# First quad's projections computed in two steps in separate PSUM banks, its half-precision rows written before they are read back

**Trace summary.** The page is one execution under the profiler, slowest core; times in us unless marked ns, Lnnn a source line. Parts: engine busy times, 40 slices in busy tenths (PEclk is TensorE's granted clock), DMA queues, the critical chain, the costliest instruction groups (busy, mean ns, idle before and its releaser), DMA issues.

```text
span 1828.4 us, 59342 instructions
## 1 busy us (share of the span) xinstructions
PE 1734.7 (95%) x18454; PEld 1332.4 (73%) x18454; DVE 1520.8 (83%) x6052; ACT 1089.8 (60%) x2657; POOL 920.8 (50%) x1448
## 2 busy tenths in 40 slices
PE   5999999999999999999999978999999999999976
PEld 3666666766666666666666657888888888888854
DVE  5799999999999999999999887877777768888865
ACT  2566656566666656565665544555555567777764
POOL 2355555555555555555555446960000027777776
PEclk9999999999999999999999998999999999999998
DMA  6766676777776777666666533555555569888875
GB/s 185 208 188 184 178 218 197 201 210 195 200 210 189 210 199 201 200 179 194 184 184 186 151 92 128 152 152 160 163 161 159 160 197 270 271 262 265 255 216 175
DMA packets 260059, 351.42 MB, mean 192 GB/s; under 512 B 35107, under 2 KB 226980, under 8 KB 251556
## 3 DMA queue, kind: packets, MB, share of 16 engines
q1 hardware_dynamic: 235172, 280.49, 52.7%
q0 software_dynamic: 24576, 67.14, 12.7%
HBM read 196.50 MB, written 150.99 MB: 190 GB/s over the span
## 4 chain that ended last, share of the span: by engine, by line
PE 75%; POOL 12%; issue 6%; DVE 3%; DMA 2%; ACT 1%; SPq 0%; DVEq 0%; POOLq 0%; ACTq 0%
PE b L1141 41%; PE ps_s L1141 22%; POOL q_room L615 12%; PE b L1219 3%; PE ps_s L1309 2%; PE b L1183 2%; DVE neg_max L816 2%; PE b L1205 1%; PE ps_s L1214 1%; PE b L1210 1%; DMA q_room<-expert_out,out_row 1%; ACT xn_t L630 1%; DMA halves<-qk_lo 0%; ACT qk_hi L685 0%; DMA halves<-qk_hi 0%
## 5 line engine op out<-in xcount | busy, mean ns | idle before, releaser
L615 POOL DMA_INDIRECT q_room<-expert_out,out_row x256 | 252.9, 988 | 344.2 <-DMA expert_out<-k_room 266.4
L533 POOL TENSOR_TENSOR mv<-ve,minus_half 128x1 f32<-128x1 f32 x256 | 142.7, 558 | 411.5 <-DVE ve L786 411.5
L1141 PE MATMUL ps_s<-xn_t,v_room 128*128 128x128 f32 x2304 | 311.2, 279 | 28.7 <-ACT xn_t L630 20.0
L1141 PEld LDWEIGHTS ps_s<-xn_t,v_room 128*128 128x128 f32 x2304 | 282.3, 193 | 39.7 <-ACT xn_t L630 23.5
L816 DVE TENSOR_REDUCE neg_max<-ps_s 128x8 f32<-128x1024 f32 x256 | 300.2, 1214 | 5.9 <-PE ps_s L1141 5.9
L642 ACT ACTIVATE probs<-ps_s 128x1024 f32<-128x1024 f32 x256 | 248.1, 1021 | 71.0 <-PE ps_s L1141 71.0
L546 POOL DMA_INDIRECT expert_in<-xn,slot_int x256 | 259.0, 1012 | 45.2 <-issue 44.9
L711 ACT ACTIVATE xn_t<-ps_s 128x128 f32<-128x128 f32 x288 | 79.8, 277 | 168.7 <-PE ps_s L1141 168.5
L1074 DVE COPY v_room<-eg_sb 128x512 f32 x288 | 126.4, 439 | 38.9 <-PE ps_s L1141 32.7
L630 ACT ACTIVATE k_room<-b 128x256 f32<-128x256 f32 x288 | 110.4, 383 | 67.0 <-PE b L1141 62.3
L1141 PE MATMUL b<-xn_t,gu_sb 128*128 128x256 f32 x512 | 128.3, 396 | 22.4 <-DVE v_room L1121 22.3
(11 more groups left out here) (164 smaller groups left out, 3937.8 us busy)
## 6 DMA issues: line engine op xcount, KB each, us to landing
x_sb<-expert_in SPq DMA_DIRECT2D x288, 128.0 KB, 2.5
expert_out<-k_room SPq DMA_DIRECT2D x288, 128.0 KB
k_room<-halves SPq DMA_DIRECT2D x128, 256.0 KB, 4.1
q_room<-halves SPq DMA_DIRECT2D x128, 256.0 KB, 3.8
halves<-qk_hi SPq DMA_DIRECT2D x192, 128.0 KB
x_sb<-in_x SPq DMA_DIRECT2D x128, 128.0 KB, 3.3
c_t<-in_ctx_t SPq DMA_DIRECT2D x32, 512.0 KB, 4.4
halves<-qk_lo SPq DMA_DIRECT2D x128, 128.0 KB
```

The lines of the kernel that those rows point to most:

```text
L533: g.tensor_tensor(target[b.slot][:, 2:3], source[b.slot][:], minus_half[:], ALU.pow).then_inc(done, 1)
L615: g.indirect_dma_start(dst[i.slot8], None, ys_dram[part][:, :], bass.IndirectOffsetOnAxis(ap=out_row[:, column:column + 1], axis=0)).then_ ...
L1141: return t.matmul(dst, left, right, start=first, stop=last, skip_group_check=shared)
```

**Old kernel.**

- median of 3 runs: 1830.18 us (1829.24 to 1832.24)
- profiled execution: 1830.19 us, span 1828.4 us
- PE busy: 1734.7 us (95%)
- DVE busy: 1520.8 us (83%)
- ACT busy: 1089.8 us (60%)
- POOL busy: 920.8 us (50%)
- chain that ended last, by engine: PE 75%, POOL 12%, issue 6%, DVE 3%, DMA 2%

**Task.**

```python
x = x + xattn(layernorm(x), ctx, ctx)   # softmax(q k^T / 4) v, then @ wo_w.T + wo_b
h = layernorm(x)
x = x + h + mlp_shared(h) + sum_of_top2(gates * experts(h))
...
wq = (q @ wq_w.T + wq_b).reshape(b, t, H, DH)
wk = (k @ wk_w.T + wk_b).reshape(b, t, H, DH)
scores = jnp.einsum('bthd,bshd->bhts', wq, wk) / jnp.sqrt(jnp.float32(DH))
```

**Patch.** Job 0 stays in step 2; jobs 1, 2 and 3 are all computed in step 3, and the first quad's four jobs use the four banks of `ps_s` (the scores' tile, not yet in use) in place of b4. Steps 4 and 5 have no job; from step 6 on all is as before. SyncE handles job 0 in its step 3, and in step 4 it writes the halves of jobs 1, 2 and 3, then reads back 1 and 2, loads batch 8's x, and reads back 3. Batch 3's x and the Q weights are sent earlier at the start. ScalarE runs one small copy ahead of its first wait on VectorE.

```diff
+    def projections_at(i):
+        if i.number < 6:
+            return [Batch(0, n, BATCHES, 8) for n in {2: (0,), 3: (1, 2, 3)}.get(i.number, ())]
+        return [i.before(2)] if i.before(2).exists() else []
...
-        ps_proj = b4[:, :]
+        def ps_proj(job):
+            return ps_s[:, job.slot4, :] if job.number < 4 else b4[:, :]
...
-            for b in (1, 2):
+            for b in (1, 2, 3):
                 load_x(Batch(0, b, BATCHES))
             sp.dma_start(qk_bias[:, 0:2], wk_b).then_inc(wk_in, 16)
-            sp.dma_start(wv_sb[:], chunked(wv_t)).then_inc(wv_in, 16)
             sp.dma_start(wq_sb[:], chunked(wq_t)).then_inc(wq_in, 16)
             sp.dma_start(qk_bias[:, 2:4], wq_b).then_inc(wq_in, 16)
+            sp.dma_start(wv_sb[:], chunked(wv_t)).then_inc(wv_in, 16)
...
-                if n.exists():
-                    after(sp, S["x_res_done"], n.before(8))
-                    after(sp, S["xn_done"], n.before(8))
-                    load_x(n)
+                if n.exists() and n.number not in (3, 8):
+                    load_x_when_free(n)
...
-                if job.exists():
-                    keep_halves(job)
+                if i.number == 4:
+                    first_jobs = [Batch(0, k, BATCHES, 8) for k in range(4)]
+                    for k in (1, 2, 3):
+                        write_halves(first_jobs[k])
+                    for k in (1, 2):
+                        read_halves(first_jobs[k])
+                    load_x_when_free(Batch(0, 8, BATCHES, 8))
+                    read_halves(first_jobs[3])
+                elif job.exists() and job.number in (0, *range(4, BATCHES)):
+                    write_halves(job)
+                    read_halves(job)
...
+            act.wait_ge(consts, 1)
+            copy(spare_act[:], minus_half[:])
             act.wait_ge(setup_v, 1)
...
-                if job.exists():
+                for job in projections_at(i):
...
+                    if s.number == 0:
+                        pe.wait_ge(S["lo_done"], 4)
...
-                    after(pe, S["lo_done"], job.before(1))
+                    if job.number > 4:
+                        after(pe, S["lo_done"], job.before(1))
```

More of the change, by code:

```diff
@@ L214, in two @@
             return [sb(f"{name}{n}", shape, dt) for n in range(2)]
+        spare_act = sb("spare_act", [P, 1])
         spare_pool, spare_dve = two("spare_pool", [P, 1]), two("spare_dve", [P, 1])
@@ L375, in load_x, with load_x_when_free @@
                 sp.dma_start(x_sb[n.slot8][:], rows(x, n)).then_inc(x_in[n.slot8], 16)
+            def load_x_when_free(n):
+                after(sp, S["x_res_done"], n.before(8))
+                after(sp, S["xn_done"], n.before(8))
+                load_x(n)
             def load_ctx(q):
@@ L394, in _, with write_halves @@
                 sp.dma_start(dst, src).then_inc(w_in, 16)
-            def keep_halves(job):
+            def write_halves(job):
                 kind, q = job.slot4, quad_of(job)
-                room, stacked, group = halves_dram[q.slot, kind], (k_t, q_t)[kind // 2][q.slot], 64 * (kind % 2)
+                room = halves_dram[q.slot, kind]
                 after(sp, S["lo_done"], job)
-                writes = ((0, qk_hi), (1, qk_lo), (2, qk_hi))[:3 if kind < 2 else 2]
-                for block, half in writes:
+                for block, half in ((0, qk_hi), (1, qk_lo), (2, qk_hi))[:3 if kind < 2 else 2]:
                     if kind == 0 and block == 2:
@@ L405, in keep_halves, with read_halves @@
                     sp.dma_start(room[block], half[kind][:]).then_inc(halves_out[kind], 16)
-                after(sp, halves_out[kind], q, 16 * len(writes))
+            def read_halves(job):
+                kind, q = job.slot4, quad_of(job)
+                room, stacked, group = halves_dram[q.slot, kind], (k_t, q_t)[kind // 2][q.slot], 64 * (kind % 2)
+                after(sp, halves_out[kind], q, 48 if kind < 2 else 32)
                 for n, block in enumerate((0, 1) if kind < 2 else (0, 0)):
@@ L630, in copy @@
                 return a.activation(dst, src, ACT.Copy)
+            act.wait_ge(consts, 1)
+            copy(spare_act[:], minus_half[:])
             act.wait_ge(setup_v, 1)
             def step(i):
-                job, b, s, o = i.before(2), i.before(3), i.before(LEAD), i.before(LEAD + 1)
+                b, s, o = i.before(3), i.before(LEAD), i.before(LEAD + 1)
                 w, p = i.before(LEAD + 2), i.before(LEAD + 3)
@@ L676, in step @@
                                  ACT.Exp, scale=-1.0).then_inc(S["gate_exp"], 1)
-                if job.exists():
+                for job in projections_at(i):
                     kind = job.slot4
-                    if isinstance(job.number, int) and job.number == 0:
+                    if job.number == 0:
                         act.wait_ge(wk_in, 32)
-                    if isinstance(job.number, int) and job.number == 2:
+                    if job.number == 2:
                         act.wait_ge(wq_in, 32)
@@ L684, in step @@
                     after(act, halves_out[kind], quad_of(job).before(1), 48 if kind < 2 else 32)
-                    a.activation(qk_hi[kind][:], ps_proj, ACT.Identity, bias=qk_bias[:, kind:kind + 1]
+                    a.activation(qk_hi[kind][:], ps_proj(job), ACT.Identity, bias=qk_bias[:, kind:kind + 1]
                                  ).then_inc(S["hi_done"], 1)
@@ L808, in step @@
             def step(i):
-                n, job, s, o = i.before(-1), i.before(2), i.before(LEAD), i.before(LEAD + 1)
+                n, s, o = i.before(-1), i.before(LEAD), i.before(LEAD + 1)
                 w, p, k = i.before(LEAD + 2), i.before(LEAD + 3), i.before(LEAD + 4)
@@ L931, in step @@
                     after(dve, halves_out[kind], quad_of(job).before(1), 48 if kind < 2 else 32)
-                    v.scalar_tensor_tensor(qk_lo[kind][:], ps_proj, qk_bias[:, kind:kind + 1], qk_hi[kind][:],
+                    v.scalar_tensor_tensor(qk_lo[kind][:], ps_proj(job), qk_bias[:, kind:kind + 1], qk_hi[kind][:],
                                            ALU.add, ALU.subtract).then_inc(S["lo_done"], 1)
@@ L1261, in step @@
                         after(pe, S["xnt_kept"], job.before(-1))
-                    after(pe, S["lo_done"], job.before(1))
+                    if job.number > 4:
+                        after(pe, S["lo_done"], job.before(1))
                     for c in range(DC):
-                        m = mm(ps_proj, weights[:, c, (kind % 2) * P:(kind % 2 + 1) * P], source[q.slot][:, c, :],
+                        m = mm(ps_proj(job), weights[:, c, (kind % 2) * P:(kind % 2 + 1) * P], source[q.slot][:, c, :],
                                c == 0, c == DC - 1)
```

**After the run.** About level: a run takes 0.32% less time than it did.

The changed kernel takes 1825.46 us (median of 8, 1823.3 to 1826.82) beside 1831.09 us for the kernel before in the same set of runs: 5.6 us less, a ratio of 0.9968 with a 95% interval of 0.9957 to 0.9978. The profiled execution took 1825.43 us.

The account below looks back on a forecast made before the run. Bound by SyncE's serial DRAM round trips: first scores 6.3 us earlier, perhaps another 1.5 us from the clock, not all kept because of the second quad, so 1830.2 - 6.7 = 1823.5 us, range 1820.5 to 1826.2.

Parts of the forecast that it names:

- Main cause: First four jobs on SyncE: serial DRAM round trips, 5.9 us of pure waiting before first scores; jobs 1 to 3 share one.
- When TensorE is ready: Ahead of the first scores: TensorE's own order sets their start, at about 33.5 us.
- When the last reading lands: First quad's last reading, ahead of the first scores: lands near 31 us, ahead of need.
- The clock: First scored step: without the gap that left the clock at 0.63, it could be another 1.5 us shorter.
- The cap by the second quad's round trips: SyncE over the second quad: serial too, last reading moves by about 6.3 us only, so not all gain is kept.
- The sum: Whole kernel: first scores 6.3 us earlier, the shift reaches the end, 1830.2 - 6.7 = 1823.5 us.

**Why the prediction held in its sum and missed in several of its terms.**

- **Main cause: right, and shown.** The prediction said that the first four jobs go through DRAM one round trip after the other and that jobs 1 to 3 would share one. The measured 5.6 us (1831.09 to 1825.46) all hang on that: with each job written, awaited and read back in turn again, and all the rest of the change kept, the kernel took 1831.58 us, a ratio of 1.0004 (0.9995 to 1.0014), and the first scores started at 39.15 us in place of 35.23. Rearranging the projections has no value of its own, only as what makes the three low halves ready early: with one projection in a step, but the writings still in one go, the kernel took 1828.86 us (0.9985, 0.9976 to 0.9995), about half of the gain.
- **When TensorE is ready: right, a little cautious.** Foretold about 33.5 us, measured 32.63 us.
- **When the last reading lands: wrong.** The prediction had it land near 31 us, ahead of need. That leaves it about the 4.17 us that it took in the kernel before, and nothing for the two other readings and batch 8's x that now stand ahead of it in the queue. It took 7.62 us and landed at 35.1, so 2.61 us of waiting remain. The changed kernel keeps the DMA engines busy nearly all the time from 24 to 36 us (shares of 0.99 to 1.03 in stretches of 4 us, where the kernel before has 0.58 to 0.66). Taking 512 KB or 1 MB away behind the last reading moved the first scores by 0.14 and 0.31 us; one more reading of 512 KB ahead of it moved them by 2.21 us. So it waits its turn. The Trainium skill, "DMA: Bandwidth & Descriptors", section "Queues, rings and completion order", says that each DMA engine consumes the descriptors of one ring in their order. The runs agree: 512 KB issued earlier on SyncE's queue cost 2.21 us, 1 MB issued later at most 0.31.
- **Batch 8's x: not thought of.** It stands in the same queue. Sent at 26.60 us, it reached VectorE at 32.71, and VectorE, which works on it first, could not have taken the first maxima of the scores before 35.67. An earlier reading alone would have gained about 0.2 us (the maxima began at 35.88).
- **The clock: wrong in sign.** A first scored step shorter by 1.5 us was foretold, because the gap that had lowered the clock would close. It became 1.07 us longer (10.43 for 9.36 us). The gap did not close: 2.61 us of it were left, and in them the clock fell (1.00 from 34 to 34.5 us, 0.70 from 34.5 to 35) to its 1.2 GHz level. It stayed there through job 6's projection, 3.78 us for 2.92. Nor need the fall come ahead of the step: with the zero fills and the third quad's context sent later, the clock was still full when the scores began and fell inside the step, after a stretch without matmuls; the step took 10.43 us too. A gap of 2.26 us stood ahead of the scores in that kernel as well, so what a closed gap would bring stays open. In all seven kernels, with one profiled execution each, the step took 9.36 to 10.55 us; how much of the 1.07 us belongs to the change is not shown. The Trainium skill, "TensorE: Matmul & The Clock Gate", section "Part 1: The HAM clock gate", says that "the default state is throttled, and activity releases the throttle". The trace of the changed kernel agrees: 0.50 from 40 to 44 us, behind the waits for the reading and the maxima, and 1.00 from 45 us, behind a stretch of matmuls.
- **The cap by the second quad's round trips: wrong.** The prediction let them eat about 1.1 us of the gain (6.3 + 1.5 - 6.7). The changed kernel's lead is 3.70 us at the third scored batch and the same at the fifth, where the second quad begins; they ate nothing.
- **The sum.** 6.3 us earlier at the first scores was foretold, 4.59 measured; 3.70 are left after the first scored steps. The profiled spans differ by 4.8 us, the medians by 5.6 us with an interval of 4.0 to 7.9 us (0.9978 and 0.9957 of 1831.09). The lead then changes in code that the change does not touch: it is 4.15 us at batch 124, 3.30 us at batch 127, the last to be scored, and 4.8 us at the end. What makes that was not tried. So it is in part luck that the total came near the forecast, 5.6 for 6.7 us: about 1.7 us missing at the first scores and a clock term of the wrong sign are set off in part by the cap that was not needed and by what was gained late.

**What to carry to other kernels.**

When serial round trips are overlapped, the limit can move from latency to the queue, as it did here. Price the last transfer by the bytes issued ahead of it at the rate that the trace shows (here 512 KB cost 2.21 us), not by its duration when it was alone. What else is needed at the same moment, here one batch's x, goes through the same queue and has to be counted with it.

**What was not expected of the hardware.**

A reading that took 4.09 us with little ahead of it in the queue took 7.62 us behind two more readings and one batch's x, and 1 MB less issued after it changed its landing by no more than 0.31 us. The clock went down while TensorE waited for maxima inside a step, with the full clock granted at the step's start: 1.00 from 34 to 38 us, 0.51 from 38 to 40.
